# Probabilities of the one-head units of attention: multiplied by 1/sum on ScalarE in place of VectorE

## The chip, the cores and the metric

The kernel runs on one core of one Trainium2 chip. The metric is the time of one execution on the device in microseconds (us); a kernel is judged by the median of its runs. One execution of each kernel was also recorded with the hardware profiler. Engines are named as the profile names them: PE is TensorE, DVE is VectorE, ACT is ScalarE, POOL is GpSimd, SP issues DMAs.

## What is computed

Two layers on four sequences of 512 rows with 512 columns (float32): a state-space layer, a mixture of experts, causal attention and a low-rank mixture, each added to the residual x. The change touches the attention alone:

```
q, k, v = x Wq^T, x Wk^T, x Wv^T        # 16 query heads, 4 key/value heads of 128
q, k    = rms-normalised, times q_scale, k_scale
attn    = softmax(where(causal, q k^T / sqrt(128), min))
x       = x + (attn v) Wo^T
```

## The kernel before

The program runs its stages one after the other: `mamba`, `router`, `experts` twice, `attention`, `low_rank`. Each engine has its own instruction stream, written out by hand in one function per engine, and streams meet only at semaphores.

**Groups, units, steps.** The attention goes over 16 groups: 4 sequences (b = 0 to 3) by 4 key/value heads (g = 0 to 3), n = 4b + g. A group has 4 query heads by 4 row tiles of 128. Row tile i sees (i + 1) * 128 keys. The work of a group is cut into 11 units: unit 0 is row tile 0 with all four heads, units 1 and 2 are row tile 1 with two heads each, and units 3 to 6 and 7 to 10 are row tiles 2 and 3 with one head each, 384 and 512 probabilities wide. So 8 of the 11 units have one head, 128 in all. Every engine's stream goes through steps s = 0 to 10, and step s begins unit s.

**What a unit goes through.** PE writes the scores of unit s into one of two PSUM banks (`scores`, L1916, L1918). DVE takes the row maxima (L1711) and writes the negative bias nb (L1713). ACT takes the exponentials with the sums of the rows as a by-product (`exponentials`, L1590: an activation and a read of the accumulator for each head) into one of four buffers `pr`. One step later, DVE takes the reciprocal of the sum (L1721) and multiplies the probabilities by it in place (`normalise`: L1724 for one head, L1727 for several). Two steps after the scores, PE turns the unit (`turn`, L1929, 128x128 transposes), ACT copies the result out as the rounded part pT_hi (`turned_high`, L1600) and DVE the remainder pT_lo (`turned_low`, L1736). After the last unit of a row tile PE multiplies with v (`values`, L1941 to L1943, in steps 2 of the next group, 3, 5 and 9), ACT and DVE split that result (L1608, L1743), PE multiplies with the output weights (`output`, L1855 to L1857 with t_o) and DVE adds to x (L1748).

**Work for the next group** is planned into the steps by `PLAN` (`PLAN_X` where the next group starts a new sequence): projections of k, v and q (L1855 to L1857 with t_x), which ACT copies out (L1548; for q L1554 squares into t_sqq, then L1555 copies to t_qr), DVE sums the squares (L1701), PE turns q and k (L1881, L1888) and ACT copies these out with their scale (L1559 to t_qT, L1564). These jobs take two PSUM banks in turns, so a job waits until ACT has read the job before the last. With `PLAN_X` ACT and DVE also split the turned rows of x (L1541, L1685) in steps 0 and 1.

**Order inside a step.** ACT: in steps 0 and 1 `turned_high` of the group before; then `exponentials(s)`; in the steps of `AFTER_TURN` (0, 1, 2, 3, 6, 8) `turned_high(s - 2)` ahead of the jobs, in the others behind them; in steps 3 and 4 half of the rounding of the output weights (L1537), in steps 5 and 10 the rounding of the weights of the next projections (L1530). DVE: maxima and nb of unit s, `normalise(s - 1)`, the output's addition, sums of squares, `turned_low(s - 2)`. In the groups g = 0 and 1 of the first three sequences DVE then also adds gathered expert rows to the next sequence (`add_experts`, L1663, in steps 0, 1, 6, 7, 8). POOL forms the low parts of all weights (L1437, long instructions of up to 128x2048), gathers the expert rows (L1444) and takes the roots (L1461).

**Semaphores of the change.** `p_ready` counts units exponentiated, `pn_ready` units multiplied by 1/sum; `turn` on PE waits for `pn_ready`, L1925 of the listing.

Of the kernel before, what the change touches and what calls it, by code (L numbers as in the profile page):

```python
# [17 lines left out]
ALU = mybir.AluOpType  # L18
ACT = mybir.ActivationFunctionType
AX_X = mybir.AxisListType.X  # L20

P = 128
SEQS, SEQ, D = 4, 512, 512
# [20 lines left out]
QH, KVH, DH = 16, 4, 128  # L44
REP = QH // KVH
# [24 lines left out]
def spread(ap, shape):  # L70

    return ap.broadcast_to(shape)
# [1210 lines left out]
def attention(nc, io, xs, cst, zi, wts, gslot, dr):  # L1283


    with ExitStack() as ctx:
        def sb(name, shape, dt=F32):
            return ctx.enter_context(nc.sbuf_tensor("t_" + name, shape, dt))

        def sem(name):  # L1290
            return ctx.enter_context(nc.semaphore("t_" + name))

        KV, Q, O = range(3)
        UNITS = [(0, (0, 1, 2, 3)), (1, (0, 1)), (1, (2, 3))] + [(i, (h,)) for i in (2, 3) for h in range(REP)]
        NU = len(UNITS)
        FIRST = (0, 1, 3, 7)
        LAST = (0, 2, 6, 10)
        LAG, PRS = 2, 4
# [58 lines left out]
        rsum = sb("rsum", [P, TPS * REP])  # L1357
        rinv = sb("rinv", [P, TPS * REP])
        pr = sb("pr", [P, PRS, SEQ])
# [16 lines left out]
        ssk_ready, ik_ready, kn_ready, v_ready = sem("ssk_ready"), sem("ik_ready"), sem("kn_ready"), sem("v_ready")  # L1376
        q_sq, ssq_ready, rs_ready = sem("q_sq"), sem("ssq_ready"), sem("rs_ready")
        s_ps, nb_ready, p_ready, pn_ready = sem("s_ps"), sem("nb_ready"), sem("p_ready"), sem("pn_ready")
        pT_ps, pT_hi_ready, pT_lo_ready = sem("pT_ps"), sem("pT_hi_ready"), sem("pT_lo_ready")
        o_ps, o_hi_ready, o_lo_ready, w_ps, x_upd = (sem(n) for n in ("o_ps", "o_hi_ready", "o_lo_ready", "w_ps", "x_upd"))  # L1380
        ident, negmask = cst[:, 0, :], cst[:, 5, :]
# [4 lines left out]
        def after(eng, s, value):  # L1386

            if not isinstance(value, int) or value > 0:
                eng.wait_ge(s, value)
# [4 lines left out]
        def before(b, g):  # L1394
            return (b, g - 1) if g > 0 else (b - 1, KVH - 1)

        def sequences(eng, one):
            one(0, True, False)
            with eng.Fori(1, SEQS - 1) as b:
                one(b, False, False)  # L1400
            one(SEQS - 1, False, True)
# [125 lines left out]
        def _(eng):  # L1527
            def high(j, m):
                eng.wait_ge(w_ld[j], (m + 1) * 16)
                eng.activation(w_hi[j][:, :, :], raw[j][:, :, :], ACT.Copy).then_inc(hi_ready[j], 1)  # L1530
# [50 lines left out]
            def exponentials(b, g, u):  # L1581
                n = b * KVH + g
                i, heads = UNITS[u]
                w = (i + 1) * P
                eng.wait_ge(nb_ready, n * NU + u + 1)

                after(eng, pT_ps, n * NU + u + 1 - PRS)
                for k, h in enumerate(heads):
                    c = i * REP + h
                    ins = eng.activation(pr[:, (g * NU + u) % PRS, k * w:(k + 1) * w],  # L1590
                                         ps[:, (g * NU + u) % 2, k * w:(k + 1) * w], ACT.Exp, bias=nb[:, c:c + 1],
                                         scale=rs[:, g % 2, c:c + 1], accum_out=rsum[:, c:c + 1])
                ins.then_inc(p_ready, 1)

            def turned_high(b, g, u):
                n = b * KVH + g
                i, heads = UNITS[u]
                h0, nh = heads[0], len(heads)
                eng.wait_ge(pT_ps, n * NU + u + 1)
                eng.activation(pT_hi[:, 0:i + 1, h0:h0 + nh, :].rearrange("p j h n -> p h j n"),  # L1600
                               ps[:, 2 + (g * NU + u) % 2, 0:nh * (i + 1) * P].rearrange("p (h j n) -> p h j n", h=nh, n=P),
                               ACT.Copy).then_inc(pT_hi_ready, 1)
# [8 lines left out]
            def sequence(b, begin, end):  # L1611
                for g in range(KVH):
                    n = b * KVH + g
                    first, last = begin and g == 0, end and g == KVH - 1
                    for s in range(NU):
                        if s < LAG and not first:
                            turned_high(*before(b, g), NU - LAG + s)
                        if s == 2 and not first:
                            values_high(n - 1, TPS - 1)
                        exponentials(b, g, s)  # L1620
                        if s == 3:
                            values_high(n, 0)
                        if s >= LAG and s in AFTER_TURN:
                            turned_high(b, g, s - LAG)
                        if not last:
                            next_jobs(b, g, s)
                        if s in (5, 9):
                            values_high(n, (s - 1) // 4)
                        if s >= LAG and s not in AFTER_TURN:
                            turned_high(b, g, s - LAG)  # L1630
                        if s in (3, 4):
                            high_output(n, s - 3)
                        if s == 5 and not (end and g >= KVH - 2):
                            high(KV, n + 2)
                        if s == 10 and not (end and g >= KVH - 2):
                            high(Q, n + 2)
# [15 lines left out]
                    turned_k(0, 0)  # L1652
            high(Q, 1)
            sequences(eng, sequence)
            for u in range(NU - LAG, NU):
                turned_high(SEQS - 1, KVH - 1, u)
            values_high(SEQS * KVH - 1, TPS - 1)
# [2 lines left out]
        def _(eng):  # L1660
# [55 lines left out]
            def normalise(b, g, u, chain):  # L1716
                n = b * KVH + g
                i, heads = UNITS[u]
                nh, c, w = len(heads), i * REP + heads[0], (i + 1) * P
                eng.wait_ge(p_ready, n * NU + u + 1)  # L1720
                chain.done(eng.reciprocal(rinv[:, c:c + nh], rsum[:, c:c + nh]))  # L1721
                p = pr[:, (g * NU + u) % PRS, 0:nh * w]
                if nh == 1:
                    eng.tensor_scalar(p, p, rinv[:, c:c + 1], None, ALU.mult).then_inc(pn_ready, 1)  # L1724
                else:
                    p = p.rearrange("p (h k) -> p h k", h=nh)
                    eng.tensor_tensor(p, p, spread(rinv[:, c:c + nh].unsqueeze(2), [P, nh, w]), ALU.mult)\  # L1727
                       .then_inc(pn_ready, 1)

            def turned_low(b, g, u):  # L1730
                n = b * KVH + g
# [106 lines left out]
        def _(eng):  # L1838
# [83 lines left out]
            def turn(b, g, u):  # L1922
                n = b * KVH + g
                i, heads = UNITS[u]
                eng.wait_ge(pn_ready, n * NU + u + 1)  # L1925

                after(eng, pT_lo_ready, n * NU + u - 1)
                for c in range(len(heads) * (i + 1)):
                    mm = eng.transpose(ps[:, 2 + (g * NU + u) % 2, chunk(c)], pr[:, (g * NU + u) % PRS, chunk(c)], ident)  # L1929
                mm.then_inc(pT_ps, 1)  # L1930
# [357 lines left out]
```

## Time and profile before

| | us |
|---|---|
| median of 3 runs (3251.6 to 3254.59) | 3253.44 |
| the profiled execution | 3256.06 |
| span in the profile of that execution | 3254.3 |

| engine | busy us | share of the span |
|---|---|---|
| PE, matmuls | 2877.6 | 88% |
| PEld, weight loads (beside the matmuls) | 2240.9 | 69% |
| DVE | 1760.5 | 54% |
| ACT | 1192.9 | 37% |
| POOL | 882.8 | 27% |

Read the table as an average over stages with different limits. The attention's steps run from about 2094 us to 3078 us of the span, and only what is read from that stretch says something on the change. In a timeline row the first number is the start and the second the duration, both in us, and a bracket gives the idle time of the engine just ahead of the row and what ended it. "x4" at the end counts instructions merged into one row.

### The profile page before, as it was taken

The page shows a single profiled execution, that of the slowest core. Times are in us where ns is not written, and L with a number is a line of the kernel's source. Part 1 is how long each engine was busy: PE and PEld are TensorE (multiplying, and loading weights), DVE is VectorE, ACT ScalarE, POOL GpSimd, SP SyncE. Part 2 cuts the span into 40 slices and gives each one's busy share as a digit, 9 for nine tenths or more (in the row PEclk, how much of TensorE's full clock was granted, in tenths as well). Part 3 has the DMA queues.
Part 4 walks back from the last instruction along what each step waited for, and adds up shares of the span by engine and source line. Part 5 has one row for each costly group of instructions (what it writes and reads, how often), then busy time and mean ns, then how long its engine had stood idle before and what let it go on. Part 6 is the DMA issues. An engine that isn't in the chain of part 4 may idle for free. (4 is left out here: it accounts for less than half of the span.)

```text
span 3254.3 us, 40440 instructions
## 1 busy us (share of the span) xinstructions
PE 2877.6 (88%) x14418; PEld 2240.9 (69%) x14418; DVE 1760.5 (54%) x2808; ACT 1192.9 (37%) x2208; POOL 882.8 (27%) x751
## 2 busy tenths in 40 slices
PE   7989899896799799999999995588888988899798
PEld 3655556464677599999999995466766766777554
DVE  5555556654333344444444443587678577667532
ACT  3223233222211144444444442245444544555321
POOL 0422314141222411111111112454345244333000
PEclk9889899897898899999999998799999999999999
DMA  4000000002500254444444542331122122110001
GB/s 148 1 1 1 1 0 0 1 1 73 216 13 13 74 161 157 157 157 157 157 158 158 159 157 97 101 101 59 46 81 82 34 85 71 53 46 27 27 13 39
DMA packets 152687, 250.63 MB, mean 77 GB/s; under 512 B 31792, under 2 KB 73648, under 8 KB 152560
## 3 DMA queue, kind: packets, MB, share of 16 engines
q1 hardware_dynamic: 112656, 155.05, 14.9%
q0 software_dynamic: 21472, 60.36, 5.9%
q10 hardware_dynamic: 18432, 33.56, 2.7%
q8 instruction: 74, 1.21, 0.1%
q14 instruction: 53, 0.43, 0.0%
HBM read 190.07 MB, written 58.87 MB: 76 GB/s over the span
## 5 line engine op out<-in xcount | busy, mean ns | idle before, releaser
L1227 PE MATMUL e_ps<-e_w_hi,e_x_hi 128*128 128x352 f32 x1024 | 352.1, 344 | 0.0
L1229 PE MATMUL e_ps<-e_w_hi,e_x_lo 128*128 128x352 f32 x1024 | 331.1, 323 | 0.0
L1228 PE MATMUL e_ps<-e_w_lo,e_x_hi 128*128 128x352 f32 x1024 | 330.7, 323 | 0.0
L1590 ACT ACTIVATE t_pr<-t_ps,t_nb,t_rs 128x128 f32<-128x128 f32 (+3 forms) x256 | 156.8, 619 | 361.6 <-DVE t_nb L1713 361.5
L1437 POOL TENSOR_TENSOR t_w_lo<-t_raw,t_w_hi 128x2048 fp32r<-128x2048 f32 (+1 forms) x48 | 186.3, 3884 | 195.3 <-ACT t_w_hi L1537 108.8
L1855 PE MATMUL t_ps<-t_w_hi,t_x_hi 128*128 128x512 f32 (+1 forms) x512 | 186.6, 364 | 16.3 <-ACT t_qr L1555 8.2
L1107 ACT ACTIVATE e_x_hi<-e_ps 128x512 fp32r<-128x512 f32 x128 | 76.5, 597 | 337.4 <-PE e_ps L1220 337.4
L1228 PEld LDWEIGHTS e_ps<-e_w_lo,e_x_hi 128*128 128x128 f32 x1024 | 193.6, 189 | 0.0
L1227 PEld LDWEIGHTS e_ps<-e_w_hi,e_x_hi 128*128 128x128 f32 x1024 | 193.2, 189 | 0.0
L1229 PEld LDWEIGHTS e_ps<-e_w_hi,e_x_lo 128*128 128x128 f32 x1024 | 192.8, 188 | 0.0
L1173 DVE TENSOR_TENSOR e_x_lo<-e_ps,e_x_hi 128x512 fp32r<-128x512 f32 x128 | 88.5, 691 | 179.8 <-ACT e_x_hi L1107 179.8
L1083 POOL TENSOR_TENSOR e_idxp<-e_idx,zi 128x4 uint32<-128x4 uint32 x32 | 6.3, 197 | 658.7 <-PE e_ps L1220 638.6
L1856 PE MATMUL t_ps<-t_w_lo,t_x_hi 128*128 128x512 f32 (+1 forms) x512 | 177.9, 347 | 0.0
L1857 PE MATMUL t_ps<-t_w_hi,t_x_lo 128*128 128x512 f32 (+1 forms) x512 | 177.5, 347 | 0.0
L1916 PE MATMUL t_ps<-t_kT,t_qT 128*128 128x512 f32 (+3 forms) x512 | 176.8, 444 | 0.4 <-issue 0.4
L1178 DVE TENSOR_TENSOR e_h_lo<-e_ps,e_h_hi 128x384 fp32r<-128x384 f32 x128 | 71.3, 557 | 190.8 <-ACT e_h_hi L1124 190.8
L492 PE MATMUL a_ps<-a_xnT,a_w_in 128*128 128x512 f32 x384 | 174.2, 617 | 0.0
L1227 PE MATMUL e_ps<-e_w_hi,e_h_hi 128*128 128x512 f32 x384 | 151.5, 395 | 1.9 <-DVE e_h_lo L1178 1.9
L1229 PE MATMUL e_ps<-e_w_hi,e_h_lo 128*128 128x512 f32 x384 | 152.0, 396 | 0.0
L1228 PE MATMUL e_ps<-e_w_lo,e_h_hi 128*128 128x512 f32 x384 | 151.4, 394 | 0.0
L1736 DVE TENSOR_TENSOR t_pT_lo<-t_ps,t_pT_hi 128x512 fp32r<-128x512 f32 (+1 forms) x176 | 112.4, 638 | 57.0 <-ACT t_pT_hi L1600 53.9
L492 PEld LDWEIGHTS a_ps<-a_xnT,a_w_in 128*128 128x128 f32 x384 | 76.1, 199 | 95.1 <-issue 94.7
(302 smaller groups left out, 7161.4 us busy)
## 6 DMA issues: line engine op xcount, KB each, us to landing
expert_rows<-e_yo ACTq DMA_DIRECT2D x128, 256.0 KB, 3.9
e_raw_g<-in_w_gate SPq DMA_DIRECT2D x32, 704.0 KB, 4.4
e_raw_u<-in_w_up SPq DMA_DIRECT2D x32, 704.0 KB, 4.4
expert_rows<-r_zrow SPq DMA_DIRECT2D x2, 8192.0 KB, 42.3
e_raw_d<-in_w_down SPq DMA_DIRECT2D x32, 512.0 KB, 4.2
t_raw<-in_w_q SPq DMA_DIRECT2D x16, 1024.0 KB, 5.0
t_raw<-in_w_o SPq DMA_DIRECT2D x16, 1024.0 KB, 5.5
t_raw<-in_w_kv SPq DMA_DIRECT2D x16, 512.0 KB, 3.3
```

The source lines that it names most:

```text
L492: mm = eng.matmul(ps[:, 2 + m % 4, :], w_in[:, k, c0:c0 + P], xnT[:, k, :], start=(k == 0), stop=(k == KD - 1))
L1173: eng.tensor_tensor(x_lo[:, n % 2, :], ps[:, 0, :], x_hi[:, n % 2, :].bitcast(F32), ALU.subtract)\
L1227: eng.matmul(out, hi, w_hi[w][:, q, k, :], start=(k == 0), stop=False)
L1228: eng.matmul(out, hi, w_lo[w][:, q, k, :], start=False, stop=False)
L1229: mm = eng.matmul(out, lo, w_hi[w][:, q, k, :], start=False, stop=(k == ks - 1))
L1437: eng.tensor_tensor(w_lo[j][:, :, :], raw[j][:, :, :], w_hi[j][:, :, :].bitcast(F32), ALU.subtract)\
L1590: ins = eng.activation(pr[:, (g * NU + u) % PRS, k * w:(k + 1) * w], ps[:, (g * NU + u) % 2, k * w:(k + 1) * w], ACT.Exp, bias=nb[:, c:c + 1],
L1736: eng.tensor_tensor(pT_lo[at].rearrange("p j h n -> p h j n"), ps[:, 2 + (g * NU + u) % 2, 0:nh * (i + 1) * P].rearrange("p (h j n) -> p h ...
L1855: eng.matmul(out, xh, wh, start=(k == 0), stop=False)
L1856: eng.matmul(out, xh, wl, start=False, stop=False)
L1857: mm = eng.matmul(out, xl, wh, start=False, stop=(k == ks - 1))
L1916: eng.matmul(ps[:, bank, k * w:(k + 1) * w], qT[:, par, h, chunk(i)], kT[:, par, 0:w], start=True, stop=False)
```

## The change

For units of one head, DVE's `normalise` keeps the reciprocal, which now signals a new semaphore `ri_ready`, and loses the multiplication and DVE's own wait between the two. A new `normalise` on ACT waits for that reciprocal and multiplies the probabilities in place with an activation Copy whose scale is the reciprocal; it signals a second new semaphore `pa_ready`. In ACT's stream it stands right behind the exponentials of the next unit, ahead of everything else of that step, and for the last unit of all behind the last sequence. `turn` on PE waits for `pa_ready` with one-head units and for `pn_ready`, which now counts units of several heads alone, with the others.

```diff
--- before.py
+++ after.py
@@ -1376,6 +1376,7 @@
         ssk_ready, ik_ready, kn_ready, v_ready = sem("ssk_ready"), sem("ik_ready"), sem("kn_ready"), sem("v_ready")
         q_sq, ssq_ready, rs_ready = sem("q_sq"), sem("ssq_ready"), sem("rs_ready")
         s_ps, nb_ready, p_ready, pn_ready = sem("s_ps"), sem("nb_ready"), sem("p_ready"), sem("pn_ready")
+        ri_ready, pa_ready = sem("ri_ready"), sem("pa_ready")
         pT_ps, pT_hi_ready, pT_lo_ready = sem("pT_ps"), sem("pT_hi_ready"), sem("pT_lo_ready")
         o_ps, o_hi_ready, o_lo_ready, w_ps, x_upd = (sem(n) for n in ("o_ps", "o_hi_ready", "o_lo_ready", "w_ps", "x_upd"))
         ident, negmask = cst[:, 0, :], cst[:, 5, :]
@@ -1592,6 +1593,17 @@
                                          scale=rs[:, g % 2, c:c + 1], accum_out=rsum[:, c:c + 1])
                 ins.then_inc(p_ready, 1)
 
+            def normalise(b, g, u):
+
+                n = b * KVH + g
+                i, heads = UNITS[u]
+                if len(heads) > 1:
+                    return
+                c, w = i * REP + heads[0], (i + 1) * P
+                p = pr[:, (g * NU + u) % PRS, 0:w]
+                eng.wait_ge(ri_ready, n * (NU - FIRST[2]) + u - FIRST[2] + 1)
+                eng.activation(p, p, ACT.Copy, scale=rinv[:, c:c + 1]).then_inc(pa_ready, 1)
+
             def turned_high(b, g, u):
                 n = b * KVH + g
                 i, heads = UNITS[u]
@@ -1618,6 +1630,10 @@
                         if s == 2 and not first:
                             values_high(n - 1, TPS - 1)
                         exponentials(b, g, s)
+                        if s > 0:
+                            normalise(b, g, s - 1)
+                        elif not first:
+                            normalise(*before(b, g), NU - 1)
                         if s == 3:
                             values_high(n, 0)
                         if s >= LAG and s in AFTER_TURN:
@@ -1652,6 +1668,7 @@
                     turned_k(0, 0)
             high(Q, 1)
             sequences(eng, sequence)
+            normalise(SEQS - 1, KVH - 1, NU - 1)
             for u in range(NU - LAG, NU):
                 turned_high(SEQS - 1, KVH - 1, u)
             values_high(SEQS * KVH - 1, TPS - 1)
@@ -1718,14 +1735,14 @@
                 i, heads = UNITS[u]
                 nh, c, w = len(heads), i * REP + heads[0], (i + 1) * P
                 eng.wait_ge(p_ready, n * NU + u + 1)
+                if nh == 1:
+                    eng.reciprocal(rinv[:, c:c + 1], rsum[:, c:c + 1]).then_inc(ri_ready, 1)
+                    return
                 chain.done(eng.reciprocal(rinv[:, c:c + nh], rsum[:, c:c + nh]))
                 p = pr[:, (g * NU + u) % PRS, 0:nh * w]
-                if nh == 1:
-                    eng.tensor_scalar(p, p, rinv[:, c:c + 1], None, ALU.mult).then_inc(pn_ready, 1)
-                else:
-                    p = p.rearrange("p (h k) -> p h k", h=nh)
-                    eng.tensor_tensor(p, p, spread(rinv[:, c:c + nh].unsqueeze(2), [P, nh, w]), ALU.mult)\
-                       .then_inc(pn_ready, 1)
+                p = p.rearrange("p (h k) -> p h k", h=nh)
+                eng.tensor_tensor(p, p, spread(rinv[:, c:c + nh].unsqueeze(2), [P, nh, w]), ALU.mult)\
+                   .then_inc(pn_ready, 1)
 
             def turned_low(b, g, u):
                 n = b * KVH + g
@@ -1922,7 +1939,10 @@
             def turn(b, g, u):
                 n = b * KVH + g
                 i, heads = UNITS[u]
-                eng.wait_ge(pn_ready, n * NU + u + 1)
+                if len(heads) == 1:
+                    eng.wait_ge(pa_ready, n * (NU - FIRST[2]) + u - FIRST[2] + 1)
+                else:
+                    eng.wait_ge(pn_ready, n * FIRST[2] + u + 1)
 
                 after(eng, pT_lo_ready, n * NU + u - 1)
                 for c in range(len(heads) * (i + 1)):
```

## Rows read from the trace of the kernel before

**Rows 1.** Busy time by engine in the attention's stretch, mean granted PE clock (1.00 is 2.4 GHz)
```profile
2094.00:3078.00 984.00, 866.28 (x4432) 672.75 (x4432) 714.69 (x1244) 485.14 (x1080) 381.71 (x316) 0.96 0.18 58
```

**Rows 2.** Waits of PE there: us in total, times, longest
```profile
PE t_ps L1941 <- DVE t_pT_lo L1736: 34.2, 21, 4.3
PE t_ps L1855 <- POOL t_w_lo L1437: 24.1, 17, 2.1
PE t_ps L1881 <- ACT t_qT L1559: 11.8, 10, 1.4
PE t_ps L1881 <- ACT t_qr L1555: 10.3, 6, 1.9
...
PE t_ps L1849 <- DVE t_x_lo L1685: 5.9, 3, 2.0
PE t_ps L1929 <- DVE t_pr L1724: 5.4, 4, 1.9
PE t_ps L1855 <- ACT t_qT L1559: 4.7, 3, 1.6
...
PE t_ps L1855 <- ACT t_kv L1548: 0.8, 1, 0.8
```

**Rows 3.** Timeline of DVE, step 8 of group b = 2, g = 1
```profile
2720.41 0.16 DVE L1713 SCALAR_TENSOR_TENSOR t_nb<-t_mx,t_rs 128x1 f32<-128x1 f32 x1
...
2720.67 0.49 DVE L1724 TENSOR_SCALAR t_pr<-t_pr,t_rinv 128x512 f32<-128x512 f32 x1
2721.07 0.68 DVE L1748 TENSOR_TENSOR xs<-xs,t_ps 128x512 f32 x1
2721.88 0.56 DVE L1736 TENSOR_TENSOR t_pT_lo<-t_ps,t_pT_hi 128x384 fp32r<-128x384 f32 x1
```

**Rows 4.** Timeline of ACT, the same step
```profile
2720.60 0.78 ACT L1590 ACTIVATE t_pr<-t_ps,t_nb,t_rs 128x512 f32<-128x512 f32 x1 [3.19 <-DVE t_nb L1713]
2721.28 0.19 ACT L1590 ACTIVATION_READ_ACCUMULATOR t_pr<-t_ps,t_nb,t_rs 128x1 f32 x1
2721.37 0.48 ACT L1600 ACTIVATE t_pT_hi<-t_ps 128x384 fp32r<-128x384 f32 x1
```

**Rows 5.** Timeline of PE, steps 9 and 10 of the same group
```profile
2722.49 0.50 PE L1941 MATMUL t_ps<-t_pT_hi,t_v_hi 128*128 128x512 f32 x1 [1.25 <-DVE t_pT_lo L1736]
...
2727.94 0.65 PE L1881 MATMUL t_ps<-cst,t_qr 128*128 128x128 f32 x4 [1.73 <-ACT t_qr L1555]
```

**Rows 6.** DVE groups, whole stretch, by shape: busy us, mean ns, idle before
```profile
L1713 DVE SCALAR_TENSOR_TENSOR t_nb<-t_mx,t_rs 128x1 f32<-128x1 f32 x128 | 123.6, 966 | 4.4
...
L1724 DVE TENSOR_SCALAR t_pr<-t_pr,t_rinv 128x384 f32<-128x384 f32 x64 | 38.2, 597 | 2.3
L1724 DVE TENSOR_SCALAR t_pr<-t_pr,t_rinv 128x512 f32<-128x512 f32 x64 | 35.6, 556 | 2.3
```

**Rows 7.** Timeline of DVE, step 0 of group b = 1, g = 0
```profile
2345.95 4.83 DVE L1724 TENSOR_SCALAR t_pr<-t_pr,t_rinv 128x512 f32<-128x512 f32 x1
```

**Rows 8.** ACT groups, whole stretch, the same columns
```profile
L1559 ACT ACTIVATE t_qT<-t_ps,t_qks 128x512 f32<-128x512 f32 x60 | 40.8, 685 | 0.0
...
L1555 ACT ACTIVATE t_qr<-t_ps 128x512 f32<-128x512 f32 x60 | 35.8, 596 | 0.0
...
L1537 ACT ACTIVATE t_w_hi<-t_raw 128x1024 fp32r<-128x1024 f32 x32 | 34.2, 1070 | 0.0
...
L1530 ACT ACTIVATE t_w_hi<-t_raw 128x2048 fp32r<-128x2048 f32 x14 | 26.7, 1905 | 0.0
```

**Rows 9.** Timeline of ACT, end of step 4 of group b = 2, g = 1
```profile
2696.76 1.09 ACT L1537 ACTIVATE t_w_hi<-t_raw 128x1024 fp32r<-128x1024 f32 x1
```

**Rows 10.** Timeline of POOL, the same time
```profile
2697.62 0.95 POOL L1444 DMA_INDIRECT t_yg<-expert_rows,t_gsp  x1 [0.30 <-issue]
2698.58 4.55 POOL L1437 TENSOR_TENSOR t_w_lo<-t_raw,t_w_hi 128x2048 fp32r<-128x2048 f32 x1
```

**Rows 11.** Timeline of DVE, step 8 of group b = 2, g = 2
```profile
2782.27 0.56 DVE L1736 TENSOR_TENSOR t_pT_lo<-t_ps,t_pT_hi 128x384 fp32r<-128x384 f32 x1
```

**Rows 12.** Timeline of PE, step 9 of that group
```profile
2785.03 0.40 PE L1941 MATMUL t_ps<-t_pT_hi,t_v_hi 128*128 128x512 f32 x1
```

## The prediction, made from the kernel before alone

> **What bounds the kernel now.** I read the busy times of the attention's stretch first, then the list of what PE waited for there, then the timelines of the four engines side by side for a few groups, step by step. The first view [rows 1] says that PE is the busiest engine, with 866.28 of 984.00 us, and that 117.7 us of PE's time are idle; DVE is busy 714.69 us, ACT 485.14 us. Outside this stretch the change touches nothing. So the change can gain at most those 118 us, and it can lose wherever it lengthens something that PE waits for already. The second view [rows 2] names these things: the remainder pT_lo from DVE (34.2 us, 21 times), the low weights from POOL (24.1 us, 17 times), and ACT's copies qT and qr (11.8, 4.7 and 10.3 us). The probabilities themselves, which the change moves, stop PE four times in all, 5.4 us. So what matters is not how early a unit is multiplied, but what the move does to pT_lo and to ACT's copies.
>
> The timelines show the loop behind these waits. Take step 8 of group b = 2, g = 1. DVE's nb comes out at 2720.41 + 0.16 = 2720.57 [rows 3]. ACT, which had been idle 3.19 us for it, takes the exponentials, reads the accumulator and copies pT_hi, until 2721.37 + 0.48 = 2721.85 [rows 4]. DVE meanwhile multiplies the probabilities and adds an output, until 2721.07 + 0.68 = 2721.75, and begins pT_lo at 2721.88 [rows 3], right after ACT's copy. PE, idle 1.25 us, begins the product with v at 2722.49 [rows 5]. So both branches between nb and pT_lo end within 0.10 us of each other, ACT's the later. DVE then goes on with expert rows and the next maxima, whose nb starts ACT again. The loop nb, ACT, pT_lo, nb is what PE waits for here.
>
> **What the change removes.** From DVE, 128 multiplications: 38.2 + 35.6 = 73.8 us [rows 6]. An undisturbed one of 512 takes 0.49 us [rows 3]. In the loop this is worth next to nothing, because DVE's branch already ended 0.10 us ahead of ACT's; without the multiplication DVE only waits longer for pT_hi. The work that covers it is the exponentials and the copy on ACT, 2720.60 to 2721.85. The reciprocal stays and is finished while ACT is still in the exponentials, so ACT's new wait for it costs nothing; were it late, everything behind it on ACT would stand. Removed as well is a wait that one multiplication had behind a POOL instruction, 4.83 us [rows 7], for which PE stood 1.9 us [rows 2]: on ACT that unit is done before PE comes to it, a gain of 1.9 us.
>
> **What the change adds.** ACT gets 128 copies from SBUF to SBUF with a scale per partition, which no row of before shows. Nearest rows [rows 8]: 128x1024 takes 1070 ns and 128x2048 takes 1905 ns from SBUF without such a scale, so 0.815 ns for each further column and 653 ns for 512, 548 ns for 384; the scale costs 685 - 596 = 89 ns (L1559 against L1555, both 128x512). That gives 0.74 and 0.64 us. Consecutive instructions on ACT overlap by about 0.10 us (2720.60 + 0.78 against 2721.28 [rows 4]), so each new copy pushes ACT's stream by 0.64 us (512) or 0.54 us (384). Bounds: 0.50 us for 512, if neither the scale nor SBUF costs anything (596 less the overlap), and 0.74 us if nothing overlaps; I keep the middle, which rests on three rows. The Trainium skill, "ScalarE: Activation LUTs", section "What ACT_TABLE_LOAD costs", gives 186 ns plus 0.833 ns a column plus 93 ns for a pointer operand, with 93 ns of overlap between neighbours: by that, as an estimate, 0.61 and 0.50 us, and a sum of 30 us where mine below is 32 us.
>
> **Who stands behind it.** The copy sits right behind the exponentials, ahead of qr, qT, pT_hi and the rounding of weights. Where ACT's branch sets the loop, each step becomes longer by a whole copy. I go through the kinds of group:
>
> - g = 0 and 1 of the first three sequences (6 groups). In step 4 the copy delays qr and so PE by 0.54 us, but PE then waits for POOL's low weights, and POOL does not notice: the weights that ACT rounds are done at 2697.85 [rows 9], POOL is busy with gathers until 2698.57 and starts then [rows 10], so 0.72 us of room hold 0.54 us. From step 5 on there is no such cover. Steps 5, 6 and 7 carry units of 384, steps 8 and 9 units of 512: 3 * 0.54 + 2 * 0.64 = 2.90 us, all ahead of the qr for which PE waits 1.73 us in step 10 [rows 5], and 6 times in all [rows 2]. Then PE has an output product of 3 us and more ahead of it, and ACT and DVE catch up. 6 * 2.90 = 17.4 us.
> - g = 2 of the first three (3 groups). No expert rows on DVE. The copies of steps 5 and 6 are ahead of the qT for which PE waits (one of the 10 times of [rows 2]): 1.08 us. After that pT_lo is done at 2782.27 + 0.56 = 2782.83 [rows 11] and PE uses it at 2785.03 without waiting [rows 12]: 2.2 us of cover for 1.18 us more. 3 * 1.08 = 3.2 us.
> - g = 3 of the first three (3 groups). In step 0 the copy of the last unit (0.64 us) is ahead of the split of x, for which PE waits three times [rows 2]; the copies of steps 5, 6 and 7 are ahead of the qT of the three waits of 4.7 us [rows 2]. 0.64 + 1.62 = 2.26 us; 3 * 2.26 = 6.8 us.
> - The last sequence. It has no gathers, so POOL follows ACT at once and step 4 counts too: g = 0 and 1, steps 4 to 6, 1.62 us each; g = 2, step 4, 0.54 us; g = 3, which has no other work for PE, one copy in step 0, one in step 4, those of steps 7 and 8 and, at the end of all, 0.74 - 0.49 = 0.25 us: 2.6 us. Together 6.4 us.
> - Once, at the start of a sequence, PE waits for a k and v copy (0.8 us [rows 2]) that now stands behind a multiplication: 0.64 us.
>
> Sum: 17.4 + 3.2 + 6.8 + 6.4 + 0.6 - 1.9 = 32.5 us of a possible 128 copies' 75 us. In the other group starts the copy is hidden by PE's k and v projections, with about a tenth of a us to spare. On 3256.06 us for the profiled execution this is 3288.6; the median of the runs is 2.6 us lower, so I say 3286 us. With the bounds of a copy (0.50 and 0.74 for 512, the same shift for 384) the sum goes from about 24 to 38 us.
>
> **The rivals.**
>
> *Faster: DVE's branch sets the loop.* If the branch from nb over the multiplication to pT_lo were the longer one in most steps, each wait of PE for pT_lo would shorten by up to one multiplication. At most 21 * 0.5 us, and 5.4 us for the probabilities, about 16 us: 3238 us. For it speaks that DVE is the busier of the two and that its multiplications average 597 ns where 0.42 us would do [rows 6], because of waits beside POOL. The Trainium skill, "SBUF — State Buffer", section "Who interferes with whom", says that a DVE operation of this sort and a GpSimd one lock each other out for a whole instruction while ACT waits on nobody; the row of 4.83 us [rows 7] agrees. Against it: that excess comes to some 16 us in 128 instructions, and the wait mostly passes to the next locked DVE instruction (nb averages 966 ns against 0.16 undisturbed [rows 3, 6]). It decides where DVE is free later than ACT's pT_hi; in the step shown it is free 0.10 us sooner. Chance 0.09.
>
> *No change: it is hidden.* If PE, 88% busy, covered the copies as it does in step 9 of g = 2, only a few us of the 32 would be left: 3253 to 3258 us. Against it: the waits of [rows 2] repeat in nearly every group at the same steps. Chance 0.11.
>
> *Slower still.* A later nb can fall behind the start of a long POOL instruction and wait for it whole; nb averages 966 ns because that happens already [rows 6]. Once in each g = 3 group would be 2.4 us, half of POOL's 4.55 us for twice the size [rows 10]. PE's granted clock, 0.96 in the mean [rows 1], may be lower more often when PE stands longer. Together some 10 to 30 us on top: 3295 to 3315 us. Chance 0.18.
>
> **How the numbers follow.** My forecast, a loss between 24 and 38 us less a few us of cover, has 0.62. The four cases add to 1. About 0.2% (6.5 us) is what a measurement of this kernel can tell from no change. Faster by more: 0.09. Within it: 0.11. Slower by more: 0.62 + 0.18 = 0.80. The range reaches down to 3257 us, to the upper end of the hidden case, and up to 3311 us, over most of the worse one; the faster case, most of the hidden one and the tip of the worse one are left out.
>
> **What would show it.** Right: DVE's busy time in the attention down by some 74 us, ACT's up by some 88 us, with copies of about 0.64 and 0.74 us; PE's idle time up by about 30 us; the waits for qT and qr and the ones for pT_lo in step 9 longer by 1 to 2 us each; hardly any wait of PE for the probabilities; ACT not waiting for the reciprocal. Wrong: waits for pT_lo that get shorter, which would mean that DVE's branch was the later one; or ACT's copies well under 0.5 us.

## The result, and the profile after

The kernel after takes 3282.57 us (median of four runs, 3278.01 to 3285.10); the kernel before, run beside it, takes 3252.52 us (four runs, 3248.19 to 3254.59). The ratio is 1.0075 with a 95% interval of 1.0060 to 1.0091, so it is slower; the two medians stand 30.05 us apart, the ratio alone gives 24.4 us (19.5 to 29.6). The profiled execution took 3285.10 us with a span of 3283.1 us, against 3256.06 and 3254.3 before: 29 us.

The first view is the page's busy times of the whole span, after.

```profile
PE 2887.0 (88%) x14418; PEld 2247.2 (68%) x14418; DVE 1683.0 (51%) x2680; ACT 1263.5 (38%) x2336; POOL 876.9 (27%) x751
```

The second is the row of the attention's stretch, in the columns of [rows 1]: start and end, length, then busy time and instructions of PE, of its weight loads, of DVE, ACT and POOL, and PE's mean granted clock.

```profile
2094.00:3107.00 1013.00, 873.76 (x4432) 676.74 (x4432) 639.88 (x1120) 558.12 (x1210) 377.86 (x316) 0.95 0.18 57
```

Against [rows 1] the stretch is 29 us longer; its exact ends, from the first scores to the last output product, stand 26.0 us further apart than before, and PE reaches the first scores 1.1 us later. DVE is busy 74.8 us less and ACT 73.0 us more. Between the exact ends PE's idle time goes from 118.9 to 137.4 us, and PE's busy time from 867.7 to 875.2 us for the same instructions, at a mean granted clock of 0.95 instead of 0.96. So in these two executions 18.5 us are waits and 7.5 us are the same matmuls at a clock that is lower more often.

The new operation, in the groups by shape (busy us, mean ns, idle time before it), and VectorE's bound nb after, which answers to [rows 6]:

```profile
L1605 ACT ACTIVATE t_pr<-t_pr,t_rinv 128x512 f32<-128x512 f32 x64 | 46.0, 718 | 0.8 <-DVE t_rinv L1739 0.8
L1605 ACT ACTIVATE t_pr<-t_pr,t_rinv 128x384 f32<-128x384 f32 x64 | 38.7, 604 | 0.0
...
L1730 DVE SCALAR_TENSOR_TENSOR t_nb<-t_mx,t_rs 128x1 f32<-128x1 f32 x128 | 115.8, 905 | 4.4
```

A copy takes 718 or 604 ns, and ACT waited for the reciprocal once, 0.8 us. What PE waited for in the attention (us, times, longest), to be held against [rows 2]:

```profile
PE t_ps L1961 <- DVE t_pT_lo L1753: 37.4, 21, 4.3
PE t_ps L1872 <- POOL t_w_lo L1438: 20.1, 17, 2.1
PE t_ps L1898 <- ACT t_qT L1560: 19.9, 11, 2.4
PE t_ps L1872 <- ACT t_qr L1556: 13.7, 11, 1.6
PE t_ps L1949 <- ACT t_pr L1605: 12.1, 6, 3.1
PE t_ps L1905 <- DVE t_kv L1712: 10.9, 13, 2.5
PE t_ps L1898 <- ACT t_qr L1556: 10.8, 6, 2.5
```

The wait for qT grew from 11.8 to 19.9 us, that of the projections for qr from 8.2 to 13.7 us, the wait for the probabilities from 5.4 (four times) to 12.1 us (six times), now for ACT. The wait for pT_lo did not get shorter by DVE's relief: 37.4 us after 34.2. The waits for POOL's weights and for the split of x fell by 4.0 us each, to 20.1 and 1.9 us.

Step 8 of group b = 2, g = 1, the step of [rows 3] and [rows 4], in the timelines (start, length, engine, line, operation; in brackets the idle time before it and what ended that). ACT after:

```profile
2739.73 0.78 ACT L1591 ACTIVATE t_pr<-t_ps,t_nb,t_rs 128x512 f32<-128x512 f32 x1 [3.18 <-DVE t_nb L1730]
2740.41 0.19 ACT L1591 ACTIVATION_READ_ACCUMULATOR t_pr<-t_ps,t_nb,t_rs 128x1 f32 x1
2740.50 0.71 ACT L1605 ACTIVATE t_pr<-t_pr,t_rinv 128x512 f32<-128x512 f32 x1
2741.11 0.47 ACT L1612 ACTIVATE t_pT_hi<-t_ps 128x384 fp32r<-128x384 f32 x1
```

DVE after, the same step:

```profile
2739.53 0.16 DVE L1730 SCALAR_TENSOR_TENSOR t_nb<-t_mx,t_rs 128x1 f32<-128x1 f32 x1
2739.61 0.15 DVE L1739 RECIPROCAL t_rinv<-t_rsum 128x1 f32<-128x1 f32 x1
2739.68 0.67 DVE L1765 TENSOR_TENSOR xs<-xs,t_ps 128x512 f32 x1
2741.62 0.56 DVE L1753 TENSOR_TENSOR t_pT_lo<-t_ps,t_pT_hi 128x384 fp32r<-128x384 f32 x1 [1.27 <-ACT t_pT_hi L1612]
```

The copy begins at 2740.50 and pT_hi at 2741.11, so the copy pushes ACT's stream by 0.61 us. DVE, free at 2740.35, waits 1.27 us for pT_hi and starts pT_lo 2.09 us after nb's start; in [rows 3] it was 1.47 us. The whole of the copy is in the loop, and what DVE saved has turned into its own idle time. In PE's timeline of the same group two waits show where it surfaces:

```profile
2730.66 0.48 PE L1898 MATMUL t_ps<-cst,t_qr 128*128 128x128 f32 x1 [2.31 <-ACT t_qT L1560]
...
2748.29 0.43 PE L1898 MATMUL t_ps<-cst,t_qr 128*128 128x128 f32 x2 [2.34 <-ACT t_qr L1556]
```

The second was 1.73 us before [rows 5], and the first was this:

```profile
2712.03 0.33 PE L1881 MATMUL t_ps<-cst,t_qr 128*128 128x128 f32 x1 [1.33 <-ACT t_qT L1559]
```

### The profile page after: what moved, and what is told of

Its sections match the earlier page's. It is cut to its first block and busy times, and to the rows that moved or that the text cites. A ratio compares the mean times of both kernels' runs of the same rounds, so it can differ in the third digit from the quotient of the medians.

```text
span 3283.1 us, 40584 instructions
## 1 busy us (share of the span) xinstructions
PE 2887.0 (88%) x14418; PEld 2247.2 (68%) x14418; DVE 1683.0 (51%) x2680; ACT 1263.5 (38%) x2336; POOL 876.9 (27%) x751
## 5 line engine op out<-in xcount | busy, mean ns | idle before, releaser
L1872 PE MATMUL t_ps<-t_w_hi,t_x_hi 128*128 128x512 f32 (+1 forms) x512 | 186.7, 365 | 22.1 <-ACT t_qr L1556 13.7
```

Of the source, the lines that this page charges most:

```text
L1872: eng.matmul(out, xh, wh, start=(k == 0), stop=False)
```

## The experiments

**One half of the change alone: the copy.** The kernel before, with VectorE still multiplying, and on ScalarE an idle copy of the same width at the place where the change puts its own (from a constant into a spare tile; 127 copies, as the one behind the last sequence is left out).

```diff
+            def spare_copy(u):
+                i, heads = UNITS[u]
+                if len(heads) > 1:
+                    return
+                eng.activation(spare[:, 0:(i + 1) * P], cst[:, 0:i + 1, :].rearrange("p c n -> p (c n)"), ACT.Copy,
+                               scale=qks[:, 0:1])
...
                         exponentials(b, g, s)
+                        if s > 0:
+                            spare_copy(s - 1)
+                        elif not first:
+                            spare_copy(NU - 1)
```

> The kernel before, with DVE multiplying as it did, and besides an idle copy on ACT right behind the exponentials, of the same widths (384 and 512, with a scale per partition), from a constant into a spare tile that nobody reads. Theory A: the length of ACT's branch is all, DVE's relief is worth nothing there: 24 to 32 us slower than before, 3276 to 3285 us. Theory C (the loss comes from the handover: PE now waits for ACT's probabilities, later than DVE gave them): no more than a few us slower, 3251 to 3260 us, since PE still takes the probabilities from DVE.

Measured 3286.24 us (six runs), ratio 1.0101 (1.0084 to 1.0117) to the kernel before, 3254.39 us beside it. The page's busy times and the first waits of PE:

```profile
PE 2890.0 (88%) x14418; PEld 2249.4 (69%) x14418; DVE 1758.8 (54%) x2808; ACT 1263.0 (38%) x2335; POOL 885.4 (27%) x751
```

```profile
PE t_ps L1953 <- DVE t_pT_lo L1748: 38.2, 21, 4.3
...
PE t_ps L1893 <- ACT t_qT L1560: 20.0, 11, 2.4
```

DVE keeps all its work (1758.8 us, before the change 1760.5), and yet the time and these two waits are those of the changed kernel. So the copy on ACT alone makes the whole loss: 32.9 us (27.3 to 38.1), where the change lost 24.4 (19.5 to 29.6). It is not the new hand-over between engines, which this kernel doesn't have. The difference of the two, some 8 us, may be what DVE's relief gives back, but the intervals overlap; the next run takes the relief by itself.

**The other half alone: no multiplication.** The changed kernel without ACT's copy; the one-head units go to PE unnormalised (that part of the computation is left out), and PE's turn waits for the reciprocal.

```diff
-                eng.activation(p, p, ACT.Copy, scale=rinv[:, c:c + 1]).then_inc(pa_ready, 1)
...
-                    eng.wait_ge(pa_ready, n * (NU - FIRST[2]) + u - FIRST[2] + 1)
+                    eng.wait_ge(ri_ready, n * (NU - FIRST[2]) + u - FIRST[2] + 1)
```

> The changed kernel without ACT's multiplication: the probabilities of the one-head units stay unnormalised (this part of the computation is left out), DVE keeps their reciprocals, PE's turning waits for the reciprocal. It is what DVE's relief alone can give. Theory A: 1 to 6 us below the kernel before (one wait beside POOL that goes, 1.9 us, and little else), 3246 to 3251 us. Theory D (DVE's branch sets the loop in many steps, the gain is there and the change only overpays it): 10 to 20 us below, 3232 to 3242 us.

Measured 3248.82 us (eleven runs), ratio 0.9978 (0.9965 to 0.9990): 7 us less (3 to 11), theory A's size or a little more. The waits of PE:

```profile
PE t_ps L1945 <- DVE t_pT_lo L1737: 36.8, 21, 4.3
...
PE t_ps L1882 <- ACT t_qT L1560: 7.9, 8, 1.4
```

Even with the multiplication on no engine, PE waits for pT_lo 21 times and 36.8 us. So 73.8 us of DVE's work [rows 6] were worth 7 us, and a place that costs nothing could give no more than that in this order of the streams.

**The copy at another place.** The changed kernel, with ScalarE's multiplication at the end of each step's stream instead of right behind the exponentials.

```diff
-                        if s > 0:
-                            normalise(b, g, s - 1)
-                        elif not first:
-                            normalise(*before(b, g), NU - 1)
...
                         if s == 10 and not (end and g >= KVH - 2):
                             high(Q, n + 2)
+                        if s > 0:
+                            normalise(b, g, s - 1)
+                        elif not first:
+                            normalise(*before(b, g), NU - 1)
```

> The changed kernel with one move: ACT's multiplication of the unit before stands at the end of the step in ACT's stream, behind the copies qr, qT, pT_hi and the rounding of weights, in place of right behind the exponentials. As much work on ACT, as much off DVE, the same semaphores. Theory A (the place: the loss is the copy standing ahead of what PE waits for): ACT sits idle for nb after each step, the copy falls into that time, and the time comes back to that of the kernel before or a few us below, 3243 to 3256 us. Theory B (the amount: 128 copies of 0.60 to 0.72 us more on ACT and a longer way from the exponentials to the turning cost what they cost wherever they stand): 3275 to 3290 us, as the changed kernel.

Measured 3284.81 us (six runs), ratio 1.0098 (1.0082 to 1.0114). The theory that the place behind the exponentials makes the loss missed by 30 us. The waits of PE say why:

```profile
PE t_ps L1949 <- ACT t_pr L1605: 58.4, 42, 2.7
...
PE t_ps L1961 <- DVE t_pT_lo L1753: 14.5, 11, 5.2
```

The loop did get rid of the copy: pT_lo fell from 37.4 us (21 times) to 14.5 us (11 times). But the probabilities now come too late, 42 times and 58.4 us, since the end of a step on ACT lies behind copies for which ACT itself waits for PE. By the lengths of the groups (from a group's first scores to the next one's) the groups with g = 0 and 1 in the first three sequences were shorter than before the change in five cases of six, 5.6 us in sum; the others were 2.4 to 5.1 us longer each.

**Late copies only where they gained.** The copy at the end of the step, for g = 0 and 1 of the first three sequences only; VectorE multiplies everywhere else (the counts of the semaphores follow).

```diff
+        ON_ACT = (0, 1)
...
+        def on_act(b, g):
+            return g in ON_ACT and not (isinstance(b, int) and b == SEQS - 1)
...
-                if len(heads) > 1:
+                if len(heads) > 1 or not on_act(b, g):
                     return
```

> ScalarE normalises only in the first two key/value groups of the first three sequences (48 of the 128 one-head units), and there at the end of each step's work on ScalarE instead of right behind the exponentials; VectorE keeps the other 80. Theory A (a copy costs by where it stands: late in a step it costs nothing in the groups in which VectorE also adds expert rows, because VectorE is late there, and it costs 2.4 to 5 us a group in the others, because TensorE then waits for it): the six groups were 0.2 to 3.3 us shorter each in the kernel with all the copies late, 5.6 us in sum, so 3245 to 3250, about 0.998 of the kernel before. Theory B (each copy costs its share of the change's 30 us wherever it stands): 48 of 128 copies, 3260 to 3266. Theory C (the gains of single groups in that trace were only moves of the low-clock stretches): 3251 to 3255 and no sign of shorter groups.

Measured 3252.24 us (twelve runs), ratio 1.0000 (0.9989 to 1.0011), so theory A's 5 us aren't there.

```profile
PE t_ps L1978 <- DVE t_pT_lo L1770: 21.9, 11, 5.2
...
PE t_ps L1966 <- ACT t_pr L1619: 18.4, 17, 2.1
```

pT_lo falls by 12.3 us against [rows 2], and 17 waits of 18.4 us for the probabilities take its place (5.4 us before). In this trace the six groups are 8.1 us shorter, and the three g = 2 groups behind them 4.8 us longer, although nothing was moved in these: the last unit of g = 1 is handed over in their first step. One wait was exchanged for another.

**The classes of the prediction one by one.** The changed kernel's own, early place, but only in some groups: g = 2 and 3 of the first three sequences (48 units; ON_ACT is (2, 3)), g = 0 and 1 of them (48 units; (0, 1)), and the last sequence (32 units):

```diff
+        def on_act(b, g):
+            return isinstance(b, int) and b == SEQS - 1
```

> ScalarE normalises, at the changed kernel's own place right behind the exponentials, only in groups 2 and 3 of the first three sequences (48 of the 128 units). Theory A (a group loses by the copies only where a late step of ScalarE is what TensorE waits for last; by the lengths of these groups in the changed kernel's trace they lost 0.3 and 1.7 us in sum): 3253 to 3257, 1.000 to 1.0015. Theory B (each copy costs its share of the 30 us): 3260 to 3266, 1.003 to 1.004. My prediction's own terms for these groups (1.08 three times and 2.26 three times, 10.0 us): 3262.

> ScalarE normalises, at the changed kernel's own place, only in groups 0 and 1 of the first three sequences (48 of the 128 units), the groups in which VectorE also adds expert rows. Theory A (by my prediction's term for them, six times 2.90 us): 3269, 1.0054. Theory B (each copy costs its share of the 25 to 30 us wherever it stands, 0.19 to 0.23 us a copy): 3261 to 3263, 1.003 to 1.0035, the same as groups 2 and 3 alone gave (1.0031). Theory C (VectorE sets the pace in these groups, so what it is relieved of pays for a part): under 3258.

> ScalarE normalises, at the changed kernel's own place, only in the four groups of the last sequence (32 of the 128 units), in which there are no expert rows and no next rows. By my prediction's terms for them (1.62 twice, 0.54 and 2.6) 6.4 us: 3258, 1.002. By the share of the copies: 3259 to 3260. By the lengths of these groups in the changed kernel's trace (1.3, 1.3, 0.2 and 6.1 us), 8.9 us: 3261, of which the last group's 6.1 is in doubt, since the kernel before gave up to 1.9 us more there in other executions.

All differences in us; the lengths of the groups are one execution each, the last column is the ratio of the runs times the kernel before.

| groups with the copy | forecast | their lengths, changed kernel | their lengths, alone | time, alone (95%) |
|---|---|---|---|---|
| g = 0, 1 of the first three | 17.4 | 15.1 | 15.0 | +20.5 (14.3 to 27.0) |
| g = 2, 3 of the first three | 10.0 | 1.9 | 4.4 | +10.1 (5.9 to 14.0) |
| the last sequence | 6.4 | 8.9 | 9.2 | +10.1 (6.2 to 14.3) |

The medians were 3270.02, 3261.42 and 3260.59 us. In the first class the theory of a share for each copy (10 to 12 us) falls: it is dearer there, as forecast. The last sequence agrees between the two traces and the time, but a part of its lengths is not the copies': in the six traces that leave its last group alone, that group is 1.55 to 1.89 us longer than in the trace of the kernel before. In the second class lengths and time do not agree: the lengths show 2 to 4 us, the runs 6 to 14. PE's idle time tells more. With the copies in g = 2 and 3 alone it is 5.9 us above the kernel before in the three g = 3 groups and 0.8 us in the g = 2 groups (1.1 and 0.1 in the trace that moves the last sequence alone), while the matmuls of the g = 3 groups took 2.3 us less. So the waits are in g = 3, and the lengths hide a part of them. One execution differs from the next by several us outside these groups as well: PE reached the first scores 8.6 us earlier in the profiled execution of this kernel than in that of the kernel before.

Between the first scores and the last output product the three classes add 7.3, 5.6 and 6.9 us to PE's idle time, 19.8 in sum, and the change adds 18.5: as waits they add up. The three times do not: they add to 40.7 us, more than the 24.4 of the change (19.5 to 29.6) and the 32.9 of the copy alone (27.3 to 38.1). That stays open.

**A hold-up behind GpSimd.** In the g = 2 groups the traces showed less loss than forecast, and this is what DVE's timeline in step 5 of b = 2, g = 2 shows. Before:

```profile
2762.47 5.63 DVE L1713 SCALAR_TENSOR_TENSOR t_nb<-t_mx,t_rs 128x1 f32<-128x1 f32 x1
```

POOL before, the same time:

```profile
2762.53 4.55 POOL L1437 TENSOR_TENSOR t_w_lo<-t_raw,t_w_hi 128x2048 fp32r<-128x2048 f32 x1
2767.03 1.04 POOL L1466 TENSOR_TENSOR t_v_hi<-t_kv,t_none 128x512 fp32r<-128x512 f32 x1
```

DVE after:

```profile
2781.60 4.39 DVE L1730 SCALAR_TENSOR_TENSOR t_nb<-t_mx,t_rs 128x1 f32<-128x1 f32 x1
```

POOL after:

```profile
2781.41 4.57 POOL L1438 TENSOR_TENSOR t_w_lo<-t_raw,t_w_hi 128x2048 fp32r<-128x2048 f32 x1 [0.29 <-ACT t_w_hi L1538]
```

Before, nb ends at 2768.10, with v_hi (2768.07): it stood through two instructions of POOL. After, it ends at 2785.99, with the weights alone (2785.98), 1.2 us less. To see whether this is worth time, the kernel before was run with only the order of POOL's queue changed.

```diff
-                        split_v((bd, gd), gd, chain)
                         root_q(n + 1, gd % 2, 0, chain)
+                        split_v((bd, gd), gd, chain)
```

> The kernel before, with GpSimd's split of the values (its two instructions on t_v_hi and t_v_lo) moved one place back in its queue, behind the first root of the query norms; nothing else is changed. That root waits for VectorE, so it can't start while VectorE's negated bound of unit 5 is held up. Theory A (that instruction is held up for 5.6 to 6.0 us instead of 4.4 since a second GpSimd instruction, t_v_hi with 1.05 us, gets in ahead of it, and this is on the loop that sets the pace): nb of unit 5 takes 4.4 to 5.0 us in the nine groups in which it takes 5.63 to 6.05, and the time falls by 0.9 to 1.1 each, 8 to 10 us, to 3242 to 3245. Theory B (the second hold-up is covered by other work): nb is shorter as in A, the time stays at 3250 to 3255. Theory C (the hold-up is not by the second instruction): nb stays at 5.6 to 6.0 and so does the time.

Measured 3246.30 us (twelve runs), ratio 0.9979 (0.9968 to 0.9989): 7 us less. The nb of the same step, and all of them:

```profile
2753.33 4.64 DVE L1713 SCALAR_TENSOR_TENSOR t_nb<-t_mx,t_rs 128x1 f32<-128x1 f32 x1
```

```profile
L1713 DVE SCALAR_TENSOR_TENSOR t_nb<-t_mx,t_rs 128x1 f32<-128x1 f32 x128 | 116.1, 907 | 4.4
```

The 128 bounds take 7.5 us less than in [rows 6] and the time falls by 6.8 us (3.6 to 10.4): about one for one as far as that interval tells, as theory A has it, though a little less than it said. With the split two places further back:

```diff
                             low(KV, n + 2)
+                        root_q(n + 1, gd % 2, 0, chain)
                         root_q(n + 1, gd % 2, 1, chain)
+                        split_v((bd, gd), gd, chain)
```

> The kernel before, with GpSimd's split of the values two places further back: behind the low part of the next key/value weights and the first two roots of the query norms. Theory A (whatever of GpSimd gets in ahead of the bound of unit 5 is on the loop): nb of unit 5 falls from 4.6 to 5.05 us, as it was with the split one place back, to about 4.4 in the nine groups, nothing else is held up instead, and the time is 1 to 4 us below that kernel's 3246: 3242 to 3246, 0.997. Theory B (the split now holds up another instruction of VectorE, for 1 us or more, in unit 6 or 7): 3246 to 3252.

Measured 3243.36 us (twelve runs), ratio 0.9975 (0.9964 to 0.9985). In the trace:

```profile
2743.95 4.66 DVE L1713 SCALAR_TENSOR_TENSOR t_nb<-t_mx,t_rs 128x1 f32<-128x1 f32 x1
```

The nb stays at 4.66 us, not 4.4: it arrives 0.06 us ahead of the weights' start at 2744.01 and leaves 0.03 us behind their end, 2748.58, so nothing else was in it. The interval is that of one place back; these two orders beat both kernels of the change, and the runs don't tell them apart.

**Both ideas together**, late copies for g = 0 and 1 and the split one place back.

> Both of the last ideas: the late copies in the first two groups of the first three sequences, and GpSimd's split of the values one place back. If both gains are real and add up: 3236 to 3242. If the shorter hold-up of unit 5's bound leaves VectorE early enough in those groups, the late copies have nothing left to give there and it comes out with the split alone, 3242 to 3246. If the split gives nothing: as with the late copies alone, 3245 to 3250.

Measured 3253.48 us (twelve runs), ratio 1.0001 (0.9989 to 1.0012). None of the three expectations held: with the copies the gain of the split is gone. In its trace the nine bounds are short (4.65 to 5.06 us), as with the split alone, and the g = 2 groups are 0.1 to 0.2 us longer than before instead of 0.9 shorter. So the late hand-over of the unit before them costs about 1.1 us in each of three groups; the rest of the 7 us I can't place.

## Why the prediction came out as it did

The time, 3282.57 us, lies 3.4 us below the forecast of 3286.0 and inside 3257 to 3311; the loss is 24 to 30 us where 32.5 were said. Of the steps:

- *The loop through ACT sets the pace, DVE's branch is the earlier one.* Held. DVE waited for pT_hi 1.27 us in the step shown, and the two halves of the change run alone (1.0101 with the copy, 0.9978 without any multiplication) put the loss on ACT. The faster rival wanted shorter waits for pT_lo: they are 37.4 us, not fewer than 34.2. That the wait for pT_lo in step 9 would grow by 1 to 2 us missed in the group shown: it fell from 1.25 [rows 5] to 0.86 us.
- *A copy takes 0.64 or 0.74 us and pushes by 0.54 or 0.64.* Too long: 0.604 and 0.718 us, pushing by 0.51 and 0.61 us in most steps. ACT's busy time rose by 73.0 us, not by 88, since busy time counts the overlap of two instructions once. The Trainium skill, "ScalarE: Activation LUTs", section "What ACT_TABLE_LOAD costs", was nearer (by its figures, an estimate, 599 and 705 ns).
- *g = 0 and 1: 2.90 us a group, 17.4 us.* Nearly held. Whole groups were 0.5 to 4.1 us longer, 15.1 in sum, but they also differ by the clock: the matmuls of the last output product took 3.3 us in some groups and up to 4.9 in others, before as after. The stretch from the product that waits for POOL's weights to the last output product of the group is steadier. In b = 2, g = 1, before and after:

```profile
2703.19 0.50 PE L1855 MATMUL t_ps<-t_w_hi,t_o_hi 128*128 128x512 f32 x1 [1.85 <-POOL t_w_lo L1437]
2729.08 0.50 PE L1855 MATMUL t_ps<-t_w_hi,t_o_hi 128*128 128x512 f32 x1 [0.48 <-DVE t_o_lo L1743]
```

```profile
2720.81 0.50 PE L1872 MATMUL t_ps<-t_w_hi,t_o_hi 128*128 128x512 f32 x1 [1.35 <-POOL t_w_lo L1438]
2749.43 0.50 PE L1872 MATMUL t_ps<-t_w_hi,t_o_hi 128*128 128x512 f32 x1 [0.48 <-DVE t_o_lo L1760]
```

It is 28.62 us where it was 25.89, 2.73 us longer. In the other five groups it is 1.70 us (b = 0, g = 0) and 2.71 to 2.79 us longer, 15.4 in sum, and the same to 0.04 us with the idle copy and with the copies in g = 0 and 1 alone. Where these groups have no copy (no multiplication; the second and the third class alone) it is within 0.05 us of the kernel before, except that b = 0, g = 0 is 1.0 us shorter. Three pushes of 0.51 us and two of 0.61 make 2.75 us, so here each step did become longer by a whole copy. In the five groups that lost 2.7 to 2.8 us, PE's idle time in this stretch rose by anything from 0.5 to 2.4 us in these three kernels while the length stayed, so the loop sets the length and slower matmuls only fill PE's waits. That is why the split over waits was rougher: the wait for qT took 0.98 us and the one for qr 0.61. The copy of step 4 was absorbed, as said: nb came 0.50 us later against the start of POOL's weights in b = 2, g = 1, stood 5.54 us instead of 6.03, and ended with v_hi as before.
- *g = 2: 1.08 us each.* This step failed. These groups were 0.03, 0.13 and 0.12 us longer. The copies did delay ACT, and POOL's weights with it (an idle 0.29 us for ACT's rounding), but the delay let nb in behind one POOL instruction instead of two and made it 1.2 us shorter. The split one place back, which does the same to nb without any copy, shortened these three groups by 0.87 to 0.89 us, so the hold-up is worth about what two copies cost. The prediction had the opposite as a rival, an nb that comes too late and pays a whole instruction; the hold-up moved the other way.
- *g = 3: 2.26 us each.* Nearly held as waits, not as lengths. PE's idle time in the three groups rose by 1.3, 2.0 and 2.2 us. The wait for the probabilities came as a new wait, 1.72 us at the start of each of the three, in place of 1.3 of the 2 us for the split of x [rows 2]; the rest stands ahead of k's turning and qT. The groups were only 2.19, 0.26 and -0.79 us longer, because in the last two the matmuls took 1.8 and 3.0 us less at a granted clock that rose from 0.92 and 0.90 to 0.95.
- *The last sequence: 6.4 us.* The first three groups gave 2.8 for 3.8, and 3.5 of PE's idle time. The last gave 6.1 for 2.6, and its timeline adds up. In PE's waits there are 1.91 us more at the turn of unit 10 of the group before (2.08 for 0.17), 0.78 less at the product behind it, 0.51 and 1.08 more at two products with v (3.12 for 2.61, 1.38 for 0.30) and 0.23 more at the end (1.80 for 1.57): 2.95 us, near the forecast. The other 3 us are matmuls at the lower clock: before, one run of nine of them followed PE's waits in this group, after, three, each matmul 0.19 us further from the next. This is not the copies' doing alone: in the six traces that leave this group as it was there are two or three such runs too, and the group is 1.55 to 1.89 us longer than before, so 4.2 to 4.6 of the 6.1 us can be theirs. PE after, at the first of the runs:

```profile
3048.84 0.66 PE L1949 MATMUL t_ps<-cst,t_pr 128*128 128x128 f32 x4 [2.08 <-ACT t_pr L1605]
3050.90 0.61 PE L1961 MATMUL t_ps<-t_pT_hi,t_v_hi 128*128 128x512 f32 x1 [1.41 <-DVE t_pT_lo L1753]
3051.31 0.63 PE L1962 MATMUL t_ps<-t_pT_lo,t_v_hi 128*128 128x512 f32 x1
3051.74 0.63 PE L1963 MATMUL t_ps<-t_pT_hi,t_v_lo 128*128 128x512 f32 x1
...
3054.65 0.40 PE L1961 MATMUL t_ps<-t_pT_hi,t_v_hi 128*128 128x512 f32 x1
3054.89 0.39 PE L1962 MATMUL t_ps<-t_pT_lo,t_v_hi 128*128 128x512 f32 x1
```

- *Hardly any wait for the probabilities; a gain of 1.9 us from the hold-up that goes.* Wrong in part. The 1.90 us behind POOL are gone, but half of it was paid back: PE's next wait in that group, for pT_lo, grew from 0.68 to 3.31 us, and the product behind it begins 0.96 us earlier in the group than before. And there are 12.1 us in six waits against 5.4 in four: three times 1.72 us for g = 3, 3.12 us at the start of b = 2 where it was 1.73, and the two in the last group. The product at the start of b = 2 that had waited for the k and v copy waits no more behind those 3.12 us; it begins 0.30 us later in the group, where 0.64 us were said.
- *The clock.* The prediction kept it among the causes of the slower rival. PE's busy time between the exact ends did rise by 7.5 us, while its idle time rose by 18.5 us where the terms, all of them waits, came to 32.5. That the change causes the 7.5 us isn't shown: among the kernels that lost nothing, PE is busy there between 857.4 us (the split two places back) and 874.6 us (both ideas together).

So the sum came out near because the loop's length in g = 0 and 1, its largest term, nearly held: 15.4 us of 17.4. The copies were taken as too long, the g = 2 term never came, and half of the gain was paid back. That slower matmuls in the last group, which no term had, made up a part of the difference is luck.

## What to carry to other kernels

Before work is moved from a busier engine to an idler one, find the loop in the step and see whose branch ends last: here the engine with 49% busy time in the stretch [rows 1] was the one that could take nothing more, and 74 us taken from the other were worth 7. A place further back in the queue is no remedy if the consumer waits for it: the late copies freed the loop and cost the same in hand-overs. To size such a change, measure a stretch that the loop paces: its length came out the same to some hundredths of a us from trace to trace, where whole groups moved by 1.6 us with the clock. Where two engines hold each other up, look at what follows in the other one's queue; a change of order there gave 7 us for nothing.

## What was not expected of the hardware

A DVE instruction with two inputs in SBUF that is held up by a POOL instruction is not always let in when that one ends. The nb that began 0.06 us ahead of POOL's weights stood through the weights and the next POOL instruction, v_hi (5.63 us, end 0.03 us behind v_hi's); the one that came 0.19 us behind their start stood through the weights only (4.39 us). Being ahead is not what tells them apart: after the change, five nb that came 0.02 to 0.04 us behind the start stood through both, as this one of b = 2, g = 1 (DVE, then POOL):

```profile
2716.24 5.54 DVE L1730 SCALAR_TENSOR_TENSOR t_nb<-t_mx,t_rs 128x1 f32<-128x1 f32 x1
2716.20 4.55 POOL L1438 TENSOR_TENSOR t_w_lo<-t_raw,t_w_hi 128x2048 fp32r<-128x2048 f32 x1
2720.70 1.04 POOL L1467 TENSOR_TENSOR t_v_hi<-t_kv,t_none 128x512 fp32r<-128x512 f32 x1
```

The Trainium skill, "SBUF — State Buffer", section "Who interferes with whom", says that a DVE instruction with two SBUF inputs contends with a GpSimd instruction that reads SBUF, and that issue order decides who blocks. By the starts in these rows, which are rough on POOL, the nb that began first was still the one that waited, and for two instructions.

The matmuls of the attention also took 7.5 us more at a mean granted clock of 0.95 than at 0.96 [rows 1], and which groups had the lower clock changed from kernel to kernel. In the last group the runs at the lower clock followed waits of 1.4 to 2.1 us, and the longest wait, 3.12 us, was followed by none; with the copies in g = 2 and 3 alone, one followed a wait of 2.60 us. What makes them move was not tried.
